# Routing weight multiplied into the gate half by VectorE from PSUM, with one GpSimd multiplication for a tile

### What is the reference?

```python
def _swiglu(h):
    x_glu, x_lin = jnp.split(h, 2, axis=-1)
    x_glu = jnp.minimum(x_glu, 7.0)
    x_lin = jnp.clip(x_lin, -7.0, 7.0)
    return x_glu * jax.nn.sigmoid(1.702 * x_glu) * (x_lin + 1.0)

h = jnp.einsum('th,ehf->tef', t, w1) + b1        # t: 192 channels, h: 16 x 384
h = _swiglu(h)
y = jnp.einsum('tei,eih->teh', h, w2) + b2
out = jnp.einsum('teh,te->th', y, full_w) * K    # full_w: routing weights, 4 of 16 not zero
```

### What was edited?

The spread routing weight stays in its PSUM bank. VectorE's second instruction of a tile becomes one that limits the gate half and multiplies it by the bank. ScalarE's copy and one GpSimd multiplication go. TensorE writes the weight of tile `t - 1` in step `t`, and `B_W` counts as read when VectorE's instruction is done.

```diff
-TILE_LAG, Y_LAG = 2, 4
+W_LAG, TILE_LAG, Y_LAG = 1, 2, 4
@@ TensorE, step t, behind the products of the linear half
-                    if on_d:
+                    dw, fw = ffn_at(k, t - W_LAG)
+                    if runs(dw):
                         claim_w()
-                        mm(B_W[:, 0:COLS], sel[:, 128 * f:128 * f + 128], wT16[dp], start=True, stop=True
+                        mm(B_W[:, 0:COLS], sel[:, 128 * fw:128 * fw + 128], wT16[dw % 2], start=True, stop=True
                            ).then_inc(d_w_ps.sem, 1)
-                        last_reader[0] = (d_w, d, f)
+                        last_reader[0] = (d_w, dw, fw)
@@ ScalarE
-                    if runs(d):
-                        sc.wait_ge(*d_w_ps.at(d, f))
-                        S.copy(wb[f % LRING][:], B_W[:, 0:COLS]).then_inc(d_w.sem, 1)
@@ GpSimd, tile(b, t)
-                pool.wait_ge(*d_p.at(b, t))
-                G.tensor_tensor(u[t % RING][:], u[t % RING][:], lin[t % LRING][:], ALU.mult).then_inc(d_half.sem, 1)
-                pool.wait_ge(*d_half.at(b, t))
                 pool.wait_ge(*d_w.at(b, t))
-                G.tensor_tensor(u[t % RING][:], u[t % RING][:], wb[t % LRING][:], ALU.mult).then_inc(d_act.sem, 1)
+                G.tensor_tensor(u[t % RING][:], u[t % RING][:], lin[t % LRING][:], ALU.mult).then_inc(d_act.sem, 1)
@@ VectorE, tile(b, t)
                 ts(lin[t % LRING][:], lin[t % LRING][:], 2.0 * LIMIT * WSCALE, (1.0 - LIMIT) * WSCALE, ALU.min, ALU.add)
-                ts(u[t % RING][:], u[t % RING][:], GLU_MAX, None, ALU.min).then_inc(d_p.sem, 1)
+                ve.wait_ge(*d_w_ps.at(b, t))
+                V.scalar_tensor_tensor(u[t % RING][:], u[t % RING][:], GLU_MAX, B_W[:, 0:COLS], ALU.min, ALU.mult
+                                       ).then_inc(d_w.sem, 1)
```

More of the change, by code:

```diff
@@ L191, in build @@
         lin = [lring[:, COLS * i:COLS * i + COLS] for i in range(LRING)]
-        wb = [lring[:, COLS * i:COLS * i + COLS] for i in range(LRING, 2 * LRING)]
         stage = [v[:, 0:2 * CHUNK].rearrange("p (t f) -> p t f", t=2) for v in (uring, lring)]
@@ L289, in build @@
         d_w = Signal("d_w", TILES)
-        d_p = Signal("d_p", TILES)
-        d_half = Signal("d_half", TILES)
         d_act = Signal("d_act", TILES)
```

### Where does the old version spend its time?

The page is one execution under the profiler, slowest core; times in us unless marked ns, Lnnn a source line. Parts: engine busy times, 40 slices in busy tenths (PEclk is TensorE's granted clock), DMA queues, the critical chain, the costliest instruction groups (busy, mean ns, idle before and its releaser), DMA issues.

```text
span 679.1 us, 8644 instructions; the slowest of 8 cores (672.8 to 679.1 us)
## 1 busy us (share of the span) xinstructions
PE 507.2 (75%) x2784; PEld 296.6 (44%) x2784; DVE 494.5 (73%) x1031; ACT 357.4 (53%) x764; POOL 382.7 (56%) x381
## 2 busy tenths in 40 slices
PE   0447326268534389997798999886998997999994
PEld 0213103134212145664455656554565664666664
DVE  4432999788989998999987989999798527531211
ACT  0136565545553676675547686653753444444441
POOL 3050464822343827659655687775767755666662
PEclk9999999999999999997959999986999899999998
DMA  4610621110030000000000000000000000000000
GB/s 105 108 56 0 187 93 47 47 46 1 5 114 9 0 2 0 1 2 1 0 1 2 13 5 1 2 1 0 1 9 10 1 1 0 2 17 3 0 1 17
DMA packets 8984, 15.47 MB, mean 23 GB/s; under 512 B 2378, under 2 KB 6346, under 8 KB 8810
## 3 DMA queue, kind: packets, MB, share of 16 engines
q1 hardware_dynamic: 8940, 14.93, 8.4%
HBM read 13.75 MB, written 1.18 MB: 22 GB/s over the span
## 4 chain that ended last, share of the span: by engine, by line
DVE 43%; PE 32%; ACT 7%; POOL 7%; issue 6%; DMA 2%; SPq 1%; DVEq 0%; POOLq 0%; ACTq 0%
PE bank L571 13%; PE bank L604 9%; DVE ee L1120 7%; DVE q L975 5%; DVE ee L1139 4%; POOL ee L875 3%; DVE pat L975 3%; DVE uring L974 2%; PE bank L588 2%; DVE lring L975 2%; DVE th L975 2%; DVE xq L975 2%; PE bank L516 1%; DVE rmax L1094 1%; DVE pf L974 1%
## 5 line engine op out<-in xcount | busy, mean ns | idle before, releaser
L840 POOL TENSOR_TENSOR uring<-uring,lring 128x384 f32<-128x384 f32 x96 | 116.0, 1208 | 99.6 <-DVE uring L974 97.0
L604 PE MATMUL bank<-w,uring 128*128 128x192 f32 x576 | 123.6, 354 | 0.0
L843 POOL TENSOR_TENSOR uring<-uring,lring 128x384 f32<-128x384 f32 x96 | 115.3, 1202 | 7.5
L571 PE MATMUL bank<-tT,w1h 128*128 128x384 f16 x384 | 98.0, 338 | 9.5 <-ACT lring L755 8.0
L604 PEld LDWEIGHTS bank<-w,uring 128*128 128x128 f32 x576 | 95.6, 197 | 17.1 <-issue 16.4
L571 PE MATMUL bank<-tT,w1l 128*128 128x384 f16 x384 | 97.1, 336 | 0.0
L975 DVE TENSOR_SCALAR lring<-lring 128x384 f32<-128x384 f32 x96 | 39.9, 416 | 74.6 <-ACT lring L755 74.6
L755 ACT ACTIVATE lring<-bank,lift 128x384 f32<-128x384 f32 x96 | 55.9, 582 | 56.9 <-POOL uring L843 28.1
L683 ACT ACTIVATE uring<-bank 128x384 f32<-128x384 f32 x96 | 47.2, 491 | 65.5 <-PE bank L571 65.3
L875 POOL TENSOR_SCALAR ee<-ee,rs 128x187 f32<-128x187 f32 x96 | 47.1, 510 | 46.9 <-DVE rs L1126 46.9
L1120 DVE SCALAR_TENSOR_TENSOR ee<-ee,consts,q 128x187 f32<-128x187 f32 x144 | 71.5, 561 | 0.0
(11 more groups left out here) (197 smaller groups left out, 981.7 us busy)
## 6 DMA issues: line engine op xcount, KB each, us to landing
lring<-in_w SPq DMA_DIRECT2D x4, 768.0 KB, 4.8
uring<-in_w SPq DMA_DIRECT2D x4, 768.0 KB, 5.3
w<-in_w SPq DMA_DIRECT2D x1, 2304.0 KB, 14.6
x<-in_x SPq DMA_DIRECT2D x8, 192.0 KB
ee<-in_wqk SPq DMA_DIRECT2D x1, 960.0 KB, 9.2
out<-res SPq DMA_DIRECT2D x8, 96.0 KB
x<-in_x SPq DMA_DIRECT2D x8, 88.5 KB
ai<-recip SPq DMA_DIRECT2D x1, 480.0 KB, 5.0
```

The lines of the kernel that those rows point to most:

```text
L571: last = mm(ps[:, 0:COLS], w[:, col:col + 128], T[:, j, :], start=n == 0, stop=n == 4)
L604: last = mm(o, slot_cols(u[t3 % RING][:, :], s), w2[:, t3, :], start=False, stop=t3 == TILES - 1, skip_group_check=True)
L840: G.tensor_tensor(u[t % RING][:], u[t % RING][:], lin[t % LRING][:], ALU.mult).then_inc(d_half.sem, 1)
L843: G.tensor_tensor(u[t % RING][:], u[t % RING][:], wb[t % LRING][:], ALU.mult).then_inc(d_act.sem, 1)
```

### What were the times without the change?

| what | before |
|---|---|
| time, median of 3 runs | 678.17 us (676.89 to 679.4) |
| profiled execution: its own span, slowest core | 679.1 us (cores 672.8 to 679.1) |
| PE (TensorE) busy | 507.2 us, 75% |
| DVE (VectorE) busy | 494.5 us, 73% |
| ACT (ScalarE) busy | 357.4 us, 53% |
| POOL (GpSimd) busy | 382.7 us, 56% |
| chain that ended last, by engine | DVE 43%, PE 32%, ACT 7%, POOL 7%, issue 6% |

### What happened to the run time?

The kernel now needs 1.4% more time.

| what | before | after |
|---|---|---|
| time, median | 677.80 us (676.89 to 679.4, 4 runs) | 688.18 us (683.15 to 691.74, 4 runs) |
| ratio to before, 95% interval | | 1.0144 (1.0096 to 1.0193) |
| profiled execution: slowest core's span | 679.1 us | 681.4 us |
| VectorE busy | 494.5 us | 462.8 us |
| GpSimd busy | 382.7 us | 257.0 us |

The kernel is 10 us slower. Three engines have less to do, VectorE by 32 us. The profiled execution is the quickest of the four after the change and only 2.3 us longer than the profiled one before, so its trace shows the smaller end of the loss. Over all eight cores of the four runs the median core took 680.6 us, where it took 673 to 674 us in runs of the kernel before, so about 7 of the 10 us are lost on the median core, and the rest only on the slowest one.

A forecast was written before the change was run, and what follows sets the result against it. It took TensorE and VectorE, both about 90% busy from 250 to 560 us, to bound what counts. End -1, less VectorE work -15 and lockstep +18 us gave 680 us, range 662 to 699.

The forecast's parts named there:

- nothing would change after 560 us but the end: After 560 us TensorE is busy 106 of 119 us, its products untouched: nothing expected but about 1 us at the end.
- The 1 us that was to come off the very end: Last tile's latency: one GpSimd multiplication drops out, claimed to save about 1 us.
- TensorE and VectorE are both busy about 90% of the time: From 250 to 560 us, with GpSimd and ScalarE busy about two thirds; removed work shortens no bound engine by itself.
- the new instruction would cost what another PSUM addition of 552 ns does: VectorE's tile instruction, 250 to 560 us: 62 tiles save (606 - 552) ns each, about 3 us.
- fewer GpSimd multiplications would leave VectorE less disturbed: VectorE, 250 to 560 us: 3 us on the linear half's limit, some 9 us on other instructions; 15 us with new instruction.
- the lockstep: 250 to 560 us: TensorE loses about two steps of lead, VectorE one; 2 to 3 us per eight steps, about +18 us.
- The strongest way to the other side: Lost lead was unused, the ring of three already holding TensorE near VectorE: 663 us; faster by over 0.5% had chance 0.37.
- the sum: Whole kernel: -1 - 15 + 18, so 680 us.

### Why the prediction named the right mechanism and sized the waits too small

The main cause: the change keeps the bank of the routing weight, which all small products share, until VectorE's in-order stream reaches the tile. In a kernel with one GpSimd multiplication and the weight written late, letting VectorE instead of ScalarE free that bank, and nothing else, moved the time from 0.992 to 1.0331 of the kernel before, about 28 us. TensorE then waited 36.7 us for VectorE's tile instruction, and not at all where ScalarE frees the bank.

The account of the 10 us, by differences between kernels that each change the one thing named, as ratios to the kernel before and in parts of 678 us. The ratios have intervals of 0.2 to 0.5%, so a part is good to some 2 to 5 us:

| part | ratios | us |
|---|---|---|
| one multiplication on GpSimd, one on VectorE, from the SBUF copy | 1 to 0.9731 | -18 |
| weight of a tile written one step later | 0.9731 to 0.992 | +13 |
| bank free only after VectorE's tile instruction | 0.992 to 1.0331 | +28 |
| VectorE reads PSUM, no copy on ScalarE | 1.0331 to 1.0144 | -13 |

These times are of the slowest core. By the median core the same parts are -18, +12, +22 and -9 us, 7 us in all: the bank held by VectorE is the largest cost by either count, and some 6 of its 28 us fall on the slowest core alone.

- That nothing would change after 560 us but the end was nearly right. In the last block's experts a tile came every 3.06 us before and after. But one stop of the new kind falls into that stretch, the transposes at 574 us, with 4.70 us of idle time instead of 3.29.
- The 1 us that was to come off the very end did not. From the start of TensorE's last products of a linear half to VectorE's addition of the experts' sum it is 5.9 us before and 6.3 us after: one multiplication less, but the last weight is written a step later.
- That TensorE and VectorE are both busy about 90% of the time from 250 to 560 us was read from the first two stretches. Over the whole of it TensorE is busy 91%, VectorE 86%, and after 490 us VectorE is busy 67%.
- That the new instruction would cost what another PSUM addition of 552 ns does was right: 551 ns in the mean over 96, against 566 ns for the limit it replaced.
- That fewer GpSimd multiplications would leave VectorE less disturbed, for 15 us in all, had the right way. VectorE's limit of the linear half fell from 416 to 362 ns, and the softmax sums (144 instructions) from 561 to 519 ns. With one multiplication moved to VectorE and ScalarE's copy kept, without new waits, VectorE was busy 17 us less and the kernel was 18 us quicker. In the change VectorE was busy 32 us less, twice the forecast, but the waits take a part in that: with the waits alone and two GpSimd multiplications as before it was busy 16 us less too, in a slower kernel.
- How the 18 us come about is in part open. A ring of four instead of three for the linear half, before the change, took ScalarE's wait for GpSimd from 28.1 to 5.8 us and gave 0.999, so it isn't the buffer alone. How much is VectorE's own time and how much GpSimd's shorter latency for the projection wasn't separated.
- The term that was mis-sized is the lockstep, "2 to 3 us for every eight steps, eight times: about +18 us". It was an estimate from no row. The waits alone, with two GpSimd multiplications, cost 24 us (702.6 us, 1.0351), and put on the kernel with one multiplication and the copy kept they cost 28 us (0.9731 to 1.0144, which is 13 + 28 - 13 of the table, so the direct read of PSUM is in it). The estimate took the late weight and the held bank as one. The moved work was worth 18 us without the waits and 14 us with them, for 15 forecast, and the 1 us at the end was not there. So the sum came to 680 where 688 was measured.
- "The strongest way to the other side", that the lead that is lost had not been in use and 663 us would come out, is refuted. 660.7 us came out where the lead was kept, and 688.2 us where it was lost. VectorE waited 132.9 us for the weight product, where it had waited 74.6 us for the linear half, and TensorE waited 30.7 us for VectorE's tile instruction, where it had waited 2.0 us for ScalarE's copy.
- Writing the weight ahead of the linear half, 0.9 us sooner, was thought to give some back and cost 11 us more (1.0314). TensorE's waits for the bank rose by 9 us in the profiled execution, since the weight then had to wait for ScalarE's reads of the small products written just before it.
- In the runs after the change that were not profiled the slowest core had a mean granted clock of 0.954 to 0.955 and took 685 to 690 us, in the profiled one 0.971 and 681 us. How far the waits make the clock fall, or the other way round, wasn't tried. Nor was a bank of its own for the weight.

The profile shows how GpSimd disturbs VectorE. These are GpSimd and VectorE before the change, in the same 4 us:

```profile
504.56 1.00 POOL L843 TENSOR_TENSOR uring<-uring,lring 128x384 f32<-128x384 f32 x1
505.52 1.11 POOL L840 TENSOR_TENSOR uring<-uring,lring 128x384 f32<-128x384 f32 x1
```

```profile
504.62 1.16 DVE L975 TENSOR_SCALAR lring<-lring 128x384 f32<-128x384 f32 x1
505.70 1.15 DVE L974 TENSOR_SCALAR uring<-uring 128x384 f32<-128x384 f32 x1
506.77 0.54 DVE L1255 TENSOR_TENSOR res<-res,bank 128x384 f32<-128x384 f32 x1
```

Both limits last until the multiplication beside them is over, 1.15 us for a 0.35 us instruction. The addition from a PSUM bank keeps its 0.54 us, though GpSimd multiplies from 506.71 us on. Over all tiles before the change, 45 of 96 limits of the gate half ran beside a GpSimd instruction and 24 of these took over 0.7 us; none of the other 51 took over 0.36 us. By the Trainium skill, "SBUF — State Buffer", section "Who interferes with whom", VectorE and GpSimd share one port pair, taken for a whole instruction by VectorE's two-port modes and, against GpSimd's reads, by two SBUF inputs, and not by an instruction with one SBUF input outside those modes. The traces agree: the new instruction took 540 to 555 ns over all tiles, 20 of which ran beside a GpSimd instruction. Its form with the copy in SBUF took 539 to 1355 ns, and of the 32 that ran beside a GpSimd instruction 15 took over 0.7 us.

### What carries over to other kernels?

When several stages share a PSUM bank, ask which engine comes to it first, and let that one read it. Here ScalarE was idle for nearly half of the span, and its copy of 0.47 us freed the bank for TensorE. With the weight written late in both, the kernel with that copy was 15 us quicker than the one in which VectorE reads the bank (0.992 against 1.0144). Judge a removed copy by whom its bank waits for afterwards: move the arithmetic first, keep the copy, and measure that (here 0.9731). Here the moved multiplication with the copy kept was the better kernel by 28 us against the change as it was made.

### What did the runs show of the hardware?

A VectorE instruction with one input in PSUM and one in SBUF ran 540 to 555 ns for 128x384 in f32, also in the 20 of 96 cases in which GpSimd was at work beside it. The same instruction with both inputs in SBUF ran 539 to 1355 ns. And an engine that is 73% busy before a change can be 68% busy after it in a slower kernel: the 32 us came off VectorE's busy time, and its waits ahead of the tile instructions grew by 58 us, from 74.6 to 132.9.
